# A selective-scan stage: one of four blocks of conv and z units ahead of the scan loop, the other three beside it, and most of the output projection in the drain

**Profiler page.** One profiled execution on the slowest core, in us unless ns is written; L12 is line 12 of the kernel. 1 busy time (PEld: TensorE's weight loads), 2 busy tenths in 40 slices (PEclk: granted clock), 3 DMA queues, 4 the chain that ended last, 5 costly groups with the idle time before them and its releaser, 6 DMA issues. The chain is left out here.

```text
span 781.5 us, 14062 instructions
## 1 busy us (share of the span) xinstructions
PE 637.7 (82%) x5604; PEld 402.9 (52%) x5610; DVE 621.7 (80%) x669; ACT 363.4 (47%) x569; POOL 470.1 (60%) x239
## 2 busy tenths in 40 slices
PE   7899769995767888788788789789789787786595
PEld 4788426663424555455455555456455554552242
DVE  3356875324139999999999999999999999977774
ACT  2042216663665556556556556556556564322000
POOL 2000000001108999999999999999999999970000
PEclk9899979997986999999999999999999999998687
DMA  9500000000049779779779778887877887810002
GB/s 367 231 3 3 2 2 1 1 1 2 10 116 235 200 199 233 194 196 234 196 203 223 205 202 214 212 201 209 220 198 204 222 207 193 226 24 1 1 15 48
DMA packets 35489, 110.43 MB, mean 141 GB/s; under 512 B 6816, under 2 KB 8992, under 8 KB 35040
## 3 DMA queue, kind: packets, MB, share of 16 engines
q1 hardware_dynamic: 35200, 108.71, 52.4%
q0 software_dynamic: 224, 0.83, 0.3%
HBM read 105.97 MB, written 3.54 MB: 140 GB/s over the span
## 5 line engine op out<-in xcount | busy, mean ns | idle before, releaser
L563 POOL TENSOR_TENSOR ring<-ring,big 128x1152 f32<-128x1152 f32 x74 | 193.5, 2626 | 7.7 <-DVE ring L937 7.7
L196 PE MATMUL banks<-ring,main_params 128*128 128x288 f32 x592 | 173.9, 423 | 0.6 <-POOL ring L563 0.6
L706 ACT ACTIVATE big<-big,small 128x576 f32<-128x576 f32 x192 | 142.8, 766 | 28.8 <-DVE ring L937 15.8
L925 DVE TENSOR_TENSOR banks<-banks,big 128x576 f32<-128x576 f32 x192 | 141.8, 746 | 8.4 <-PE banks L1277 8.3
L937 DVE TENSOR_TENSOR_SCAN ring<-big,banks 128x576 f32<-128x576 f32 x111 | 146.4, 1344 | 1.5
L1276 PE MATMUL banks<-big,selectors 96*128 96x512 bf16 x192 | 73.4, 393 | 63.3 <-DVE ring L937 32.9
L196 PEld LDWEIGHTS banks<-ring,main_params 128*128 128x128 f32 x592 | 105.2, 191 | 36.1 <-issue 4.0
L539 POOL COPY big<-normed 128x288 f32<-128x288 f32 x8 | 3.0, 429 | 184.4 <-DVE normed L465 184.4
L563 POOL TENSOR_TENSOR normed<-normed,big 128x1152 f32<-128x1152 f32 x36 | 94.3, 2627 | 0.7 <-DVE normed L937 0.6
L196 PE MATMUL banks<-normed,main_params 128*128 128x288 f32 x288 | 83.5, 420 | 0.0
L706 ACT ACTIVATE banks<-big,small 128x576 f32<-128x576 f32 x64 | 47.5, 743 | 77.4 <-DVE ring L937 44.4
(11 more groups left out here) (192 smaller groups left out, 995.0 us busy)
## 6 DMA issues: line engine op xcount, KB each, us to landing
big<-bc_rows SPq DMA_DIRECT2D x256, 288.0 KB, 4.4
big<-bc_rows SPq DMA_DIRECT2D x128, 144.0 KB, 4.5
big<-toeplitz_in SPq DMA_DIRECT2D x1, 3584.0 KB, 24.5
big<-toeplitz_in SPq DMA_DIRECT2D x1, 2560.0 KB, 15.3
bc_rows<-big SPq DMA_DIRECT2D x16, 144.0 KB, 3.7
big<-toeplitz_in SPq DMA_DIRECT2D x1, 1536.0 KB, 10.2
residual<-x_in SPq DMA_DIRECT2D x2, 576.0 KB, 5.8
out<-big SPq DMA_DIRECT2D x16, 72.0 KB, 1.8
```

What stands on the lines that cost most here:

```text
L196: last = nc.tensor.matmul(PS[rows, 2 * p + a, 0:HALF], lhsT, rhs[:, bass.ds(at + a * HALF, HALF)], start=start, stop=stop, skip_group_chec ...
L563: nc.gpsimd.tensor_tensor(slots, slots, CT[k % 5], ALU.mult).then_inc(weighted, 1)
L706: nc.scalar.activation(out, DT[b % 3], ACT.Exp, scale=ANEG[:, s:s + 1]).then_inc(decay_set, 1)
L925: nc.vector.tensor_tensor(u, u, DTX[n // DS % 2], ALU.mult).then_inc(u_dve, 1)
```

**Timings so far.**

| what | value |
|---|---|
| median of 3 runs | 779.62 us |
| profiled execution | span 781.5 us |
| VectorE / TensorE / GpSimd / ScalarE busy | 80% / 82% / 60% / 47% |
| conv and z units, first two images' rows, from the end of the layernorm to the first multiply | 190.8 to 232.0 us |
| scan loop, first multiply to end of the last scan | 232.0 to 695.6 us |
| GpSimd's first weighing by C | starts at 236.64 us |
| drain: last weighing, adds, gate, projection | 695.6 to 708.0 us |
| one table load of ScalarE | 1.28 us |

**Computes.**

```python
def _mamba(x, in_w, conv_w, conv_b, x_w, dt_w, dt_b, A_log, D, out_w):
    xz = x @ in_w.T
    xc, z = jnp.split(xz, 2, axis=-1)
    ...
    xc = jax.nn.silu(jnp.transpose(xt, (0, 2, 1)))        # xt: causal depthwise conv of xc, 4 taps
    dbl = xc @ x_w.T
    dt, Bm, Cm = jnp.split(dbl, [DT_RANK, DT_RANK + D_STATE], axis=-1)
    dt = jax.nn.softplus(dt @ dt_w.T + dt_b)
    A = -jnp.exp(A_log)
    dA = jnp.exp(dt[..., None] * A)
    dBx = dt[..., None] * Bm[:, :, None, :] * xc[..., None]
    def step(h, inp):                                     # 16 states, 576 steps
        dA_t, dBx_t, C_t = inp
        h = dA_t * h + dBx_t
        y = jnp.einsum('bds,bs->bd', h, C_t)
        return (h, y)
    ...
    y = jnp.swapaxes(ys, 0, 1) + xc * D
    y = y * jax.nn.silu(z)
    return y @ out_w.T
...
y_fwd = _mamba(x_flat, *params)
y_bwd = jnp.flip(_mamba(jnp.flip(x_flat, axis=1), *params), axis=1)
```

**Change tried.** Two z units and two conv units of block 0 come ahead of the rows of image 0, and the loop starts once those rows are there; image 1's rows are made within the loop. Conv units 2 to 7 take banks 4 to 7 until tile 10, so a third place and the banks of the sums are not free until then, and the adds begin at tile 12. The z units of blocks 1 to 3 are made as 12 pieces in places. Conv and z of those blocks leave PSUM without SiLU, which six activations apply later in SBUF, each with a change of ScalarE's table and back. The reversed copy is gone: matmuls read the input backwards. There are five decay buffers for three (two in the experts' weights, which are now loaded after the last scan). Six of eight projection units are put between the last six adds of the loop.

```diff
-        STAGES = [("conv", 0, 0), ("conv", 1, 1), ("conv", 2, 0), ("rows", 0, 1), ("conv", 3, 0), ("high", 0, None),
...
+        V_AT = [None, 4, 15] + [(b - 2) * DS + V_AFTER for b in range(3, B)]
+        BC_AT = [None, 12, 18] + [(b - 2) * DS + BC_AFTER for b in range(3, B)]
+        Z_AT = [34, 46, 50, 62, 66, 78, 82, 94, 98, 110, 114, 126]
+        XC_SILU_AT = {26: 1, 58: 2, 90: 3}
+        Z_SILU_AT = {70: 1, 102: 2, 134: 3}
+        CONV_AT = {n: (3 + n // 2, n % 2) for n in range(10)}
...
-        HELD, PLACES, OWNER_AHEAD = [None] * 3, {}, {}
+        HELD, PLACES, OWNER_AHEAD = [("v", 0), ("bc", 0), ("conv", 7)], {}, {}
...
+            store_rows(0)
+            sp.wait_ge(rows_stored[0], 16)
...
+            sp.wait_ge(scanned, NTILES)
+            sp.wait_ge(dt_set, B)
+            sp.dma_start(EWB, experts_in).then_inc(experts_loaded, 16)
...
+            def z_piece_out(i, p):
+                j, a, h = z_piece(i)
+                act.wait_ge(z_mm, 2 + i + 1)
+                nc.scalar.activation(four(GZ, j, a)[:, 2 * h:2 * h + 2, :], pair(p), ACT.Copy).then_inc(z_out, 1)
...
+            def late_silu(t, j, done):
+                nc.scalar.activation(whole(t, j), whole(t, j), ACT.Silu).then_inc(done, 1)
+                nc.scalar.preload_act_table_set("natural_log_exp_and_others")
...
+            z_unit_out(0, 0)
+            z_unit_out(1, 1)
+            conv_out(0, 0, ACT.Silu)
+            conv_out(1, 1, ACT.Silu)
             nc.scalar.preload_act_table_set("natural_log_exp_and_others")
+            nc.scalar.activation(AEXP, par("alog"), ACT.Exp).then_inc(aexp_set, 1)
+            act.wait_ge(v_mm, 1)
+            nc.scalar.activation(img(scratch(0), 0), pair(0), ACT.Abs, bias=par("dtb")).then_inc(sp_step, 1)
...
+            for i in range(2 * J - 2):
+                residual_add(i)
             gate_image(B - 1)
...
+            for i in (2 * J - 2, 2 * J - 1):
+                residual_add(i)
...
+            def both_ways(c, j, start, stop):
+
+                forth = XN[c, j * L + start:j * L + stop]
+                back = XN[c, (j + 1) * L - stop:(j + 1) * L - start][:, ::-1]
+                return enumerate((forth, back))
...
+            z_unit(0, 0)
+            z_unit(1, 1)
+            pe.wait_ge(xcw_set, 1)
+            for u in range(2):
+                pe.wait_ge(z_out, u + 1)
+                conv_taps(u, u, EARLY + REST)
...
+            pe.wait_ge(xc_out, 2)
+            v_rows(0, 0)
+            bc_rows(0, 1)
+            conv_taps(2, 1, EARLY)
+            take_high(0, 1)
+            conv_taps(2, 1, REST)
+            take_middle(0, 1)
...
+            ADDS = {}
+            for s in range(NTILES):
+                ADDS.setdefault(max(s + 6, FIRST_ADD + s // 2), []).append(s)
+
+            def out_unit(i):
+                j, d = i // 2, i % 2
+                pe.wait_ge(gated_y, J * (GROUPS - 1) + j + 1)
+                if i < 3:
+                    pe.wait_ge(scanned, NTILES)
...
             for n in range(-AHEAD, NTILES + 6):
                 m = n + AHEAD
...
+                if n in CONV_AT:
+                    u, rest = CONV_AT[n]
+                    if not rest:
+                        pe.wait_ge(xc_out, u)
+                    conv_taps(u, 1, REST if rest else EARLY)
...
+                if m in Z_AT:
+                    wait_place(pe, ("z", Z_AT.index(m)))
+                    z_part(Z_AT.index(m), place_of(("z", Z_AT.index(m))))
                 if m in DVE_TILES and not late(m):
                     spread_b(m)
-                for s in adds:
+                if n >= NTILES:
+                    out_unit(n - NTILES)
+                for s in ADDS.get(n, []):
                     add_state(s)
...
+            for i in (2 * J - 2, 2 * J - 1):
+                out_unit(i)
```

More of the change, by code:

```diff
@@ L134, in build_program @@
         BT = [big(L) for _ in range(3)]
-        DECAY = [big(L) for _ in range(3)]
+        DECAY = [big(L) for _ in range(3)] + [EWB[:, i * L:(i + 1) * L] for i in range(2)]
         DTX = [big(L) for _ in range(2)]
@@ L138, in build_program @@
         STAGE = [big(L)[64:128, :] for _ in range(3)]
-        XNR = BIG[:, pos[0]:pos[0] + N]
-        TMP = [big(L) for _ in range(2)]
-        MORE = big(2 * L)
+        TMP = [big(L), EWB[:, 2 * L:3 * L]]
+        MORE = [big(2 * L) for _ in range(3)]
         pos[0] = 0
@@ L153, in build_program @@
         GLOBAL = RING[:, N:2 * N]
-        SLOT_PAIR = ([RING[:, 2 * i * L:2 * (i + 1) * L] for i in range(4)] + [MORE] +
-                     [XN[:, 2 * i * L:2 * (i + 1) * L] for i in range(2)])
+        SLOT_PAIR = [RING[:, 2 * i * L:2 * (i + 1) * L] for i in range(4)] + MORE
         PAIRS = len(SLOT_PAIR)
@@ L281, in build_program @@
         DVE_TILES = [n for n in range(NTILES) if n % DS not in POOL_U]
[L282 to L288, removed]
+        V_AT = [None, 4, 15] + [(b - 2) * DS + V_AFTER for b in range(3, B)]
[4 more added lines that the diff above has]
+        CONV_AT = {n: (3 + n // 2, n % 2) for n in range(10)}
+        AT_TILE = {n: [("tile", n)] for n in range(NTILES)}
+        for b in range(1, B):
+            AT_TILE[V_AT[b]].insert(0, ("v", b))
+            AT_TILE[BC_AT[b]].insert(0, ("bc", b))
+        for i, n in enumerate(Z_AT):
+            AT_TILE[n].insert(0, ("z", i))
+        USERS = [user for n in range(NTILES) for user in AT_TILE[n]]
         def released(user):
@@ L294, in released @@
                 return i + 1
-            return (i - PREPARED) * DS + (V_AFTER - 0.7 if kind == "v" else BC_AFTER + 2.0)
-        HELD, PLACES, OWNER_AHEAD = [None] * 3, {}, {}
+            if kind == "conv":
+                return 10.5
+            if i == 0 and kind != "z":
+                return {"v": -3, "bc": -2}[kind]
+            return {"v": V_AT, "bc": BC_AT, "z": Z_AT}[kind][i] + {"v": -0.7, "bc": 2.0, "z": -0.7}[kind]
+        HELD, PLACES, OWNER_AHEAD = [("v", 0), ("bc", 0), ("conv", 7)], {}, {}
         for user in USERS:
-            place = min(range(3), key=lambda p: -1 if HELD[p] is None else released(HELD[p]))
+            place = min(range(3), key=lambda p: released(HELD[p]))
             PLACES[user], OWNER_AHEAD[user] = place, HELD[place]
@@ L307, in wait_place @@
         def wait_place(engine, user):
-            if OWNER_AHEAD[user] is None:
-                return
             kind, i = OWNER_AHEAD[user]
-            engine.wait_ge({"tile": scanned, "v": v_set, "bc": low_set}[kind], i + 1)
+            if kind == "z":
+                engine.wait_ge(z_out, 2 + i + 1)
+            elif kind == "conv":
+                engine.wait_ge(xc_out, 2 * J)
+            else:
+                engine.wait_ge({"tile": scanned, "v": v_set, "bc": low_set}[kind], i + 1)
+                if kind == "bc":
+                    engine.wait_ge(staged, i + 1)
         def late(n):
-            owner = OWNER_AHEAD["tile", n]
-            return owner is not None and released(owner) > n - 1.6
+            return released(OWNER_AHEAD["tile", n]) > n - 1.6
         def wait_slot(engine, n):
@@ L325, in image, with wait_xc, z_piece @@
             return t[:, i * L:(i + 1) * L]
-        STAGES = [("conv", 0, 0), ("conv", 1, 1), ("conv", 2, 0), ("rows", 0, 1), ("conv", 3, 0), ("high", 0, None),
[L328 to L332, removed]
-        def scratch(b):
[L336 to L343, removed]
+        def wait_xc(engine, b):
+            if b < GROUPS:
+                engine.wait_ge(xc_out, 2)
+            else:
+                engine.wait_ge(xc_silu, b // GROUPS)
+        def scratch(b):
+            return TMP[b % 2]
+        def z_piece(i):
+            return 1 + i // 4, i // 2 % 2, i % 2
         def first_chunk(k):
@@ L503, in load_c @@
                 spread_rows(CT[k % 5], 2 * k // DS, 1, 2 * k % DS, 2, c_loaded[k % 5])
-            for b in range(PREPARED):
-                store_rows(b)
+            store_rows(0)
+            sp.wait_ge(rows_stored[0], 16)
             for n in range(-POOL_AHEAD, NTILES):
                 m = n + POOL_AHEAD
-                if m < NTILES and m % DS == 0:
-                    sp.wait_ge(rows_stored[m // DS % 3], 16 * (m // DS // 3 + 1))
+                if n % DS == DS - 2 and n // DS + 1 < B:
+                    b = n // DS + 1
+                    sp.wait_ge(rows_stored[b % 3], 16 * (b // 3 + 1))
                 if m in POOL_TILES:
@@ L514, in _ @@
                     load_c(n // 2)
-                if n >= 0 and n % DS == DS - 1 and n // DS + PREPARED < B:
-                    store_rows(n // DS + PREPARED)
+                if n == 12:
+                    store_rows(1)
+                if n == 18:
+                    store_rows(2)
+                if n >= DS and n % DS == DS - 1 and n // DS + 2 < B:
+                    store_rows(n // DS + 2)
+            sp.wait_ge(scanned, NTILES)
+            sp.wait_ge(dt_set, B)
+            sp.dma_start(EWB, experts_in).then_inc(experts_loaded, 16)
```

(176 more changed lines are left out.)

80 lines of the change are left out of this document (31 added, 49 removed).

**Outcome.** The edit cost 0.93% of the run time.

The changed kernel takes 787.22 us (median of 4 runs, 785.67 to 799.75) against 779.13 us before: a ratio of 1.0093, 95% interval 1.0055 to 1.013. (The run of 799.75 us counts as slow and stays out of the ratio, which is estimated from the single runs and is not the quotient of the two medians.) It is slower by just under 1%, although the scan does begin 24 to 26 us sooner.

A forecast was written before the change was run, and what follows sets the result against it. It took the time as the loop's start, a length set by VectorE and GpSimd, the drain and an unchanged tail. Start 22.5 us, less 2 and 1.5 in the loop and 1 in the drain, gave 18 us: 761.5 us, range 755 to 769.

The forecast's parts named there:

- Start: Before the loop: first multiply at 206 to 207 us instead of 232.0, 25 us earlier; 22.5 us entered the sum.
- GpSimd's first weighing by C: At the loop's start: expected near 214 us instead of 236.6, a gain of 22 to 23 us.
- Loop: In the scan loop, set by VectorE and GpSimd: losses of 2 and 1.5 us in the sum.
- 2 us of stalls: Loop up to tile 10: only two places free beside the conv taps, costing 2 us.
- another 1 to 2 us: Rest of the loop: z pieces and late SiLU on engines with room cost 1 to 2 us.
- Five decay buffers should hide most of a SiLU: Late SiLU in the loop: five decay buffers hide most of each, within the 1 to 2 us loss.
- Drain: After the last scan: six adds and six projection units in one TensorE queue, 10.3 us; a loss of 1 us.
- The strongest way to the other side: ScalarE too little ahead in the loop: SiLU and evictions cost 46 us, about 808 us; slower by over 1%, chance 0.05.

**Why the prediction was wrong.**

The prediction was 761.5 us, in a range of 755 to 769; the change gave 787.22 us, a ratio of 1.0093. The scan did start as much earlier as forecast, 24 to 26 us. The main cause of the outcome is that the loop then grew by 25 to 26 us where 3.5 had been allowed: TensorE and ScalarE, which had room on average, came too late for VectorE, which had none. The drain added 5.2 us where 1 had been allowed.

- **Start, right.** The first multiply was put some 25 us earlier, because the rows of image 0 were long complete when the last z units were still being evicted from PSUM. It came 16.9 us after the layernorm instead of 41.1 to 43.1. GpSimd's first weighing by C, put 22 to 23 us earlier than 236.6, came at 210.7; with the layernorm's own shift of 3.6 us between the two traces taken out, that is 22.3 us earlier.
- **Loop, the main cause.** The step that failed was the price of the work put beside the loop: "2 us of stalls" up to tile 10, and "another 1 to 2 us" for z pieces (the z units cut in twelve) and late SiLU (applied in SBUF within the loop). First multiply to end of the last scan went from 463.0 to 463.6 us up to 488.9, 25 to 26 us more, which eats the whole gain of the start. VectorE's idle time within it rose from 3.3 to 24.9 us. It was busy 198.75 of 200 us before, so any wait put on it lengthens the loop; the room on TensorE and ScalarE, averaged over the loop, said nothing of whether they would be in time.
- **First 21 tiles: the put-off adds were missed.** 11.7 us were lost before the first image was gated (53.3 us instead of 41.5). The prediction priced two places, the pairs of PSUM banks for the spread of B, against three. It did not see that TensorE's adds of the weighed tiles, when they start only at tile 12, must then come two at a time: 2 x 1.1 us and a spread give 2.27 us a tile on TensorE, over VectorE's 1.91. With the conv units made ahead of the loop but the adds still put off, the stretch took 51.5 us; with the adds on time as well, 45.9. Of these 5.6 us, 4.2 to 5.6 belong to the adds, as up to 1.4 can be a longer stretch of half clock in the first of the two runs. Some 2.3 us go with TensorE's clock: the changed kernel's opening was granted 0.71, and the same opening at 1.00 took 50.9 us. That is less than the 51.5 without conv taps, so no cost of the taps by themselves is shown. Another 4.4 us stayed with the conv units ahead and the adds on time. About half of that is a wait at tile 4, where image 1's step inputs hold one of the two places; no run took it apart. These shares come from different runs and need not add up to 11.7.
- **Late SiLU, under-priced.** The next eight images took 245.2 us from gate to gate instead of 231.6, 13.6 more. "Five decay buffers should hide most of a SiLU" failed for the decays that GpSimd's tiles need: these are written to PSUM places, not to the five buffers, and stand in the same queue of ScalarE. Moving three of the SiLU four tiles later, out of the spot behind ScalarE's wait for step inputs, brought 6.95 us back. The Trainium skill, "PSUM — Partial Sum Buffer", section "Engine vs sequencer instructions", says that the queues of ScalarE, VectorE and GpSimd are strict FIFO; the trace agrees: the decay behind a misplaced SiLU began 1.3 us of table load later than the SiLU's end, and its scan came 2.45 us late. The remaining 6.6 us go to twelve z pieces and to the SiLU where they do fit: an image with two z pieces and no SiLU took 0.57 us more than before, and one with a moved SiLU and no z piece 0.51 us more.
- **Drain, right in sign and mis-sized.** A loss of 1 us was forecast, from projection units of 0.62 us and adds of 1.1 in one queue of TensorE. Last scan to last residual add rose from 12.4 to 17.6 us, a loss of 5.2. A unit alone between two adds costs some 1.15 us, not the 0.62 that it costs in a run of units: 2.27 us for the pair, six times, 13.6 us instead of 10.3. That is 3.3 of the some 4 us by which the forecast fell short; why a unit costs more there, no run shows. With all units after the last gate the stretch took 12.4 us and the kernel 781.88 us.
- **A slower outcome was priced, but by one engine alone.** The strongest way to the other side named ScalarE's evictions and SiLU, at 808 us if all stalled. What took the gain was shared by TensorE's queue at the opening, ScalarE's in the middle and TensorE's in the drain.

With three SiLU moved and the projection put back, the kernel took 776.51 us, 0.9941 of before (0.9912 to 0.997): the early start does pay once 12 us of these losses are gone.

Open: the traces of before and after differ by 3.2 to 3.5 us, the medians by 8.1. Both traced runs of before were the longest of their sets (783.7 us as timed, against medians of 779.1 and 779.6), so some 4 us of the difference lie in runs that have no trace. Beside the later runs the kernel before had medians of 781.5 and 780.9 us, so a difference of 2 us between totals of different sets says little; each ratio is taken within one set. The stretch behind the drain, where little was changed, took 73.5 to 74.5 us in the four traces with a granted clock of 0.76 to 0.80 there, and 76.0 to 77.6 in the four with 0.70.

**What to carry to other kernels.**

Work moved beside a full engine's loop costs nothing only if it never stands ahead of something that engine waits for: read the queue of the engine that takes it, instruction by instruction, around the tile where it lands, rather than its mean busy time. When a buffer is withheld at the start, price the backlog that is worked off afterwards; two deferred pieces a tile must fit into the tile's time. A short unit slipped between two others can cost nearly twice what it costs in a run of its kind (1.15 us against 0.62 here), so filling a drain that hangs on one last chain can lengthen that chain.

**What the runs showed of the hardware that was not expected.**

Four traces share the changed kernel's opening, and how long VectorE waited there went with TensorE's granted clock. With 0.71, 0.71, 0.86 and 1.00 in the first 11.9 us of the loop, the wait at tile 4 was 4.61, 4.61, 3.76 and 2.29 us and the first 21 tiles took 53.3, 53.3, 52.4 and 50.9 us. VectorE was the full engine and TensorE was not, yet half clock on TensorE, 1.2 GHz, came with a longer loop.

The granted clock in the drain, too, differed between nearly equal kernels. With the projection units between the last adds, two traces show 1.00 there, the changed kernel's and that of the kernel with conv units ahead of the loop and timely adds, and two show half clock, 1.2 GHz. Windows of the kernel with only three SiLU moved:

```profile
680.00:684.20 4.20, 2.33 (x10) 1.51 (x8) 4.20 (x4) 2.07 (x3) 3.79 (x2) 1.00 0.00 0
684.20:690.00 5.80, 5.65 (x37) 2.54 (x38) 1.17 (x3) 0.00 (x0) 2.78 (x2) 0.64 0.45 161
690.00:700.00 10.00, 10.00 (x44) 4.19 (x42) 1.86 (x3) 0.00 (x0) 0.00 (x0) 0.50 0.00 0
```

TensorE had waited 2.02 us for the last scan, as in the changed kernel's trace, where the clock held; here it then fell while the engine was busy for all of 10 us, and unit and add took 4.3 us instead of 2.27. The drain lasted 29.4 us, 11.8 more. In the four traces with the units after the gate (before twice, and the two kernels that put the projection back) the drain took 12.4 us each time. What sets the clock there was not found.

A change of ScalarE's table cost its load and no more: in the changed kernel's trace the next activation followed 0.01 us after a load of 1.28 us (349.71 + 1.28, then 351.00), and a late SiLU with both switches took 4.73 us (346.27 to 351.00). The Trainium skill, "ScalarE: Activation LUTs", section "What ACT_TABLE_LOAD costs", gives 1283 ns for the load and 1380 ns more for a drain at every switch. The load agrees with the trace; the drain does not, as two such switches and the 2.12 us of the SiLU would make an estimated 7.4 us, and the measured 4.73 decides.
